# A product-key memory stage: threshold transposes in the idle accumulator, queries copied by VectorE

## The chip, the cores and the metric

The kernel runs on one core of one Trainium2 chip. The metric is the device time of one execution in microseconds (us). Before the change it is 4694.03 us, the median of 3 runs (4688.71 to 4697.84).

## The reference

A two-layer tower works on 128 images of 64 tokens with 64 channels, 8192 tokens in all: a convolution with a state scan, then a product-key memory with attention, a linear recurrence and a mixture of experts, with a layer norm behind each. The change is in the product-key memory alone (`_L0_ffn_ref`). For each of its 8 heads it computes

```python
q = (x @ Wq).reshape(b, n, HEADS, DIM) * DIM ** (-0.5)
kv_scores, indices = _pk(x, Wq_pk, pk_keys)      # two lists of 64 scores; top 16 of their 4096 sums; softmax
k = jnp.einsum('bnhk,bnhkd->bnhd', kv_scores, keys_table[ind])
v = jnp.einsum('bnhk,bnhkd->bnhd', kv_scores, values_table[ind])
sim = jnp.einsum('bihd,bjhd->bhij', q, k)        # causal attention inside each image of 64 tokens
out = jnp.einsum('bhij,bjhd->bhid', softmax(sim), v) @ Wo
```

So each token makes its own key and its own value out of 16 of 4096 table rows, and the tokens of an image then attend to each other.

## The kernel before

**Units.** The memory stage (function `memory`) handles 64 units: 8 heads times 8 blocks of 1024 tokens. It gathers nothing. For a unit it forms all 4096 sums of two scores, less a threshold of the token that lets exactly 16 pass, makes the exponential of what passes and nearly zero of the rest, and multiplies that 4096 x 1024 matrix by the table (4096 rows of a key and a value, 128 columns). The product falls into `acc[u % 2]`, one of two PSUM accumulators of 128 x 1024.

**The main stream.** The 4096 rows are 32 chunks of 128 rows, worked in 16 pairs, here called steps d = 0 to 15. For a step, VectorE adds `tile_a` (8 scores, each repeated 16 times) and `tile_b` (16 scores, repeated 8 times) into one of 6 `weight` buffers (`add_tiles`, L1073). ScalarE runs a Prelu of very steep slope over it (`bend`, L1022) and an Exp (`exp_bent`, L1029). TensorE makes the product of both chunks (`product`, L944). Step 10 has no VectorE part: its sum comes from two DMAs, the second of which accumulates, into the buffer `moved`. The tiles are broadcast loads from DRAM (`sT_all`) that the SP queue issues: `load_a` (L715, 8 per unit, 4 buffers) and `load_b` (L723, 4 per unit, 4 buffers). Tile_b 0 and 1 of the next unit are loaded as soon as step 13 of this unit is added, tile_b 2 and 3 as soon as step 15 is.

**The side work.** Each engine has its order written out by hand: beside step d or chunk g of unit u it does one piece for another unit. For unit u + 2 TensorE makes the raw scores (`raw_scores`, L843, into the PSUM tile `side`, after chunk 1), ScalarE copies them to `sT` (`copy_scores`, L985, at d = 3), SP stores them, TensorE transposes them into the PSUM tile `sims` (`similarities`, L855, after chunk 5), and VectorE selects from there in 33 small pieces (`select`), 20 on the lists and the rest on the candidates, beside its adds from d = 8 on. The last pieces write the threshold into `pack`; `denominators` adds the reciprocal of the softmax sum to it. TensorE transposes `pack` into a corner of `side` (`token_rows`, L870, after chunk 11), ScalarE copies that to `tok_rows` (`copy_rows`, L995, at d = 10), SP stores it (`store_rows`, L741), and GpSimd adds it to the stored scores by an accumulating DMA (`add_thresholds`, L800). SP waits for that before it loads the first tile_a of the unit.

For unit u TensorE makes the queries (`queries`, L880) right behind the raw scores, also into `sims`; ScalarE copies them out, scaled by 1/8, at its step 4 (`copy_queries`, L1001). The next `similarities` writes over `sims`, so it waits for that copy (`q_ready`). For unit u - 1 VectorE normalises the accumulator into `accS` at d = 5 (`normalized`, L1146), TensorE makes logits and values in `side` (after chunk 8), ScalarE copies the values at d = 8 (`copy_values`, L1008), and VectorE, ScalarE and TensorE do the softmax, the transposes of the probabilities (L915, L1162) and the attention (L928).

**Waits around the change.** `token_rows(n)` writes into the half of `side` that holds the values of unit n - 2, so it waits for `v_ready`, which ScalarE's copy of the values raises. `probs_transposed` waits for `rows_ready`, as it writes over the thresholds. All engines run through their instructions in order, and so does the SP queue.

Of the kernel before, what the change touches and what calls it, by code (L numbers as in the profile page):

```python
# [17 lines left out]
ALU = mybir.AluOpType  # L18
ACT = mybir.ActivationFunctionType
AX = mybir.AxisListType.X  # L20

P = 128
IMAGES, SEQ, D = 128, 64, 64
TOK = IMAGES * SEQ
BLK = 1024
HALF = BLK // 2
NBLK = TOK // BLK
TILES = BLK // P
# [17 lines left out]
D_MOVED = 10  # L46
STEEP = 1e36
J_RAW, J_SIMS, J_LOGITS, J_ROWS, J_PROBST, J_ATTEND = 1, 5, 8, 11, 18, 24
A_RAW, A_Q, A_V, A_PROBS, A_ROWS_OUT, A_OVER = 3, 4, 8, 9, 10, 10
V_ACC, V_LOGITS, V_PROBST, V_DEN, V_Y = 5, 9, 14, 15, 1  # L50
LIST_STEPS, FINAL_STEPS = 20, 10
SELECT_STEPS = LIST_STEPS + 1 + FINAL_STEPS + 2
SELECT_AT = [8 + 16 * n // SELECT_STEPS for n in range(SELECT_STEPS)]
# [499 lines left out]
def memory(core):  # L553
    nc, ins = core.nc, core.inputs
    hT, H, ident = core.hT, core.H, core.ident
    with ExitStack() as scope:
# [140 lines left out]
        with nc.Block() as block:  # L697
# [129 lines left out]
            def _(pe):  # L827
                mm = nc.tensor.matmul

                def raw_scores(v):  # L830

                    if v >= 4:
                        pe.wait_ge(q["y_ready"], v - 3)
                    elif v == 3:
                        pe.wait_ge(q["rows_ready"], 2)
                    elif v == 2:
                        pe.wait_ge(q["rows_ready"], 1)
                    elif v == 1:
                        pe.wait_ge(q["sT_ready"], 1)
                    for c in range(2):  # L840
                        cc = slice(c * HALF, (c + 1) * HALF)
                        for part in range(2):
                            last = mm(side[:, cc], score_w[:, part, v // NBLK, :], hT[:, columns(v)][:, cc],  # L843
                                      start=part == 0, stop=part == 1)
                    last.then_inc(q["raw_ps"], 1)
# [12 lines left out]
                def token_rows(n):  # L858

                    if n < UNITS:  # L860
                        pe.wait_ge(q["thr_ready"], n + 1)
                    if n > 0:
                        pe.wait_ge(q["rden_ready"], n)
                    if n >= 2:
                        pe.wait_ge(q["v_ready"], n - 1)
                    elif n == 1:
                        pe.wait_ge(q["sT_ready"], 3)
                    else:
                        pe.wait_ge(q["sT_ready"], 2)
                    nc.tensor.transpose(side[0:2 * TILES, HALF:HALF + P], pack[:].rearrange("p a t -> p (a t)"), ident[:]  # L870
                                        ).then_inc(q["rows_ps"], 1)

                def queries(v):
# [34 lines left out]
                def probs_transposed(w):  # L908
                    pe.wait_ge(q["probs_ready"], w + 1)
                    pe.wait_ge(q["v_ready"], w + 1)  # L910
                    pe.wait_ge(q["rows_ready"], min(w + 3, UNITS + 1))
                    for t in range(TILES):
                        at = (t % 2) * HALF + (t // 2) * SEQ
                        for i in range(2):
                            last = mm(side[half(i ^ (t % 2)), at:at + SEQ], probs[half(i), t, :],  # L915
                                      ident[half(i), half(i)], start=True, stop=True)
                    last.then_inc(q["probsT_ps"], 1)
# [14 lines left out]
                def product(u, c):  # L932
                    d, low = divmod(c, 2)
                    i, jp = pair(d)
                    k = u * PAIRED + d
                    if low == 0:
                        pe.wait_ge(q["w_ready"], k + 1)
                    if c % PER_Q == 0 and u % NBLK == 0:
                        pe.wait_ge(table_in[c // PER_Q], 16 * (u // NBLK + 1))
                    if c == 0 and u >= 2:  # L940
                        pe.wait_ge(q["acc_scaled"], u - 1)
                    for half in range(2):
                        cc = slice(half * HALF, (half + 1) * HALF)
                        last = mm(acc[u % 2][:, cc], table[:, jp, i, low, :], buffer(u, d)[:, low, cc],  # L944
                                  start=c == 0, stop=c == CHUNKS - 1)
                    if low == 1:
                        last.then_inc(q["w_used"], 1)
# [27 lines left out]
            @block.scalar  # L975
            def _(act):
                a = nc.scalar

                def copy_scores(v):

                    act.wait_ge(q["raw_ps"], v + 1)
                    if v > 0:
                        act.wait_ge(q["sT_out"], v * 16)
                        act.wait_ge(q["sims_ps"], v)
                    a.copy(sT[:], side[:]).then_inc(q["sT_ready"], 1)  # L985

                def exp_over(v):
                    act.wait_ge(q["exp_in"], v + 1)
                    a.activation(over_exp[:], over[:], ACT.Exp, bias=-SHIFT).then_inc(q["exp_done"], 1)

                def copy_rows(n):
                    act.wait_ge(q["rows_ps"], n + 1)
                    if n > 0:
                        act.wait_ge(q["rows_out"], 16 * n)
                    a.copy(tok_rows[:], side[0:2 * TILES, HALF:HALF + P]).then_inc(q["rows_ready"], 1)  # L995

                def copy_queries(v):
                    act.wait_ge(q["q_ps"], v + 1)
                    if v > 1:
                        act.wait_ge(q["logits_ps"], v - 1)  # L1000
                    a.activation(qT[:, v % 2], sims[0:D].rearrange("p t k -> p (t k)"), ACT.Copy,  # L1001
                                 scale=float(D) ** -0.5).then_inc(q["q_ready"], 1)

                def copy_values(w):
                    act.wait_ge(q["v_ps"], w + 1)
                    if w > 0:
                        act.wait_ge(q["y_ps"], w)
                    a.copy(values[:, :, 0:D], side[:, HALF:BLK].rearrange("p (t d) -> p t d", t=TILES)  # L1008
                           ).then_inc(q["v_ready"], 1)

                def exp_probs(w):
                    act.wait_ge(q["logits_ready"], w + 1)
                    a.activation(probs[:], probs[:], ACT.Exp).then_inc(q["probs_ready"], 1)

                def bend(k):

                    u, d = divmod(k, PAIRED)
                    if d == D_MOVED:
                        act.wait_ge(q["moved_sum"], 32 * (u + 1))
                    else:  # L1020
                        act.wait_ge(q["sum_dve"], sums(u, d))
                    a.activation(buffer(u, d)[:], buffer(u, d)[:], ACT.Prelu, alpha=STEEP  # L1022
                                 ).then_inc(q["bent"], 1)

                def exp_bent(k):

                    act.wait_ge(q["bent"], k + 1)
                    u, d = divmod(k, PAIRED)
                    a.activation(buffer(u, d)[:], buffer(u, d)[:], ACT.Exp, bias=-SHIFT  # L1029
                                 ).then_inc(q["w_ready"], 1)  # L1030

                copy_scores(0)
                copy_scores(1)
                exp_over(0)
                copy_rows(0)
                for u in range(UNITS):
                    for d in range(PAIRED):
                        k = u * PAIRED + d
                        bend(k)
                        if k > 0:  # L1040
                            exp_bent(k - 1)
                        if d == A_RAW and u + 2 < UNITS:
                            copy_scores(u + 2)
                        if d == A_Q:
                            copy_queries(u)
                        if d == A_V and u > 0:
                            copy_values(u - 1)
                        if d == A_PROBS and u > 0:
                            exp_probs(u - 1)
                        if d == A_ROWS_OUT:  # L1050
                            copy_rows(u + 1)
                        if d == A_OVER and u + 1 < UNITS:
                            exp_over(u + 1)
                exp_bent(UNITS * PAIRED - 1)
                copy_values(UNITS - 1)
                exp_probs(UNITS - 1)

            @block.vector
            def _(dve):
# [73 lines left out]
                def denominators(v):  # L1133
# [3 lines left out]
                    dve.wait_ge(q["rows_ps"], v + 1)  # L1137
                    v_.reciprocal(pack[:, 1], den[:]).then_inc(q["rden_ready"], 1)

                def normalized(w):  # L1140

                    dve.wait_ge(q["w_used"], (w + 1) * PAIRED)
# [40 lines left out]
                for u in range(UNITS):  # L1183
                    for d in range(PAIRED):
                        if d != D_MOVED:
                            add_tiles(u, d)
                        for n in range(SELECT_STEPS):
                            late, at = divmod(SELECT_AT[n], PAIRED)
                            v = u + (1 if late else 2)
                            if at == d and v < UNITS:  # L1190
                                select(n, v)
                        if d == V_ACC and u > 0:
                            normalized(u - 1)
                        if d == V_LOGITS and u > 0:
# [830 lines left out]
```

## Time and profile before

| | |
|---|---|
| time, median of 3 | 4694.03 us |
| profiled execution: its time / its span | 4713.86 us / 4712.0 us |
| TensorE matmul busy | 4469.3 us, 95% |
| VectorE busy | 4249.6 us, 90% |
| ScalarE busy | 4117.3 us, 87% |
| GpSimd busy | 286.6 us, 6% |
| DMA, mean over the span | 157 GB/s |
| granted TensorE clock, mean | 0.97 |

The memory stage takes the stretch from some 200 us to 4200 us of the span. In a row of instructions the columns are line, engine, operation, output and inputs with their shapes, count, then busy time and the mean duration of one in ns, then the idle time of the engine before them with what ended it. PE is TensorE's matmul, PEld its weight load, DVE VectorE, ACT ScalarE, POOL GpSimd, SPq the queue of DMA issues.

### The profile page before, as it was taken

How to read it: one execution, taken by the hardware profiler on the slowest of the kernel's cores; microseconds unless marked ns; L12 is line 12 of the kernel's file. 1: busy time of each engine (PE TensorE's matmuls, PEld its weight loads, DVE VectorE, ACT ScalarE, POOL GpSimd, SP SyncE). 2: the span in 40 equal slices, each digit the busy share in tenths (PEclk: the TensorE clock that was granted, in tenths of full speed). 3: DMA queues.
4: the chain of work that ended last, by engine and by line, in shares of the span. 5: the costliest groups of instructions: out<-in, count | busy, mean ns of one | idle time of the engine just before them, and what ended most of it. 6: DMA issues, size and time to landing. Idle time of an engine off the chain costs nothing. (4 is left out here: it accounts for less than half of the span.)

```text
span 4712.0 us, 62397 instructions
## 1 busy us (share of the span) xinstructions
PE 4469.3 (95%) x20999; PEld 2215.6 (47%) x20999; DVE 4249.6 (90%) x12247; ACT 4117.3 (87%) x2831; POOL 286.6 (6%) x313
## 2 busy tenths in 40 slices
PE   8499999999999999999999999999999999978798
PEld 7344444444444444444444444444444444447454
DVE  7699999999999999999999999999999999857577
ACT  4299999999999999999999999999999999966011
POOL 0000000000000000000000000000000000000011
PEclk8599999999999999999999999999999999988899
DMA  8366667677766676667766766666776766610564
GB/s 216 86 161 157 157 161 166 155 163 170 177 151 155 157 174 153 155 153 183 166 156 158 168 159 157 156 163 163 165 166 158 173 157 156 153 46 1 195 240 173
DMA packets 230069, 739.69 MB, mean 157 GB/s; under 512 B 25537, under 2 KB 59666, under 8 KB 220402
## 3 DMA queue, kind: packets, MB, share of 16 engines
q1 hardware_dynamic: 205170, 649.17, 53.3%
q0 software_dynamic: 24320, 86.00, 11.1%
q8 instruction: 166, 2.72, 0.3%
q14 instruction: 157, 1.29, 0.1%
q10 hardware_dynamic: 256, 0.52, 0.1%
HBM read 698.89 MB, written 70.26 MB: 163 GB/s over the span
## 5 line engine op out<-in xcount | busy, mean ns | idle before, releaser
L944 PE MATMUL acc<-weight,table 128*128 128x512 f32 x7680 | 3394.2, 596 | 22.4 <-ACT weight L1029 22.4
L1073 DVE TENSOR_TENSOR weight<-tile_a,tile_b 128x2048 f32<-128x2048 f32 x960 | 2213.8, 2306 | 146.9 <-DMA tile_a<-sT_all 69.1
L944 PEld LDWEIGHTS acc<-weight,table 128*128 128x128 f32 x7680 | 1434.9, 190 | 1704.4 <-issue 1652.6
L1022 ACT ACTIVATE weight<-weight 128x2048 f32<-128x2048 f32 x960 | 1824.1, 1900 | 75.3 <-DVE weight L1073 72.5
L1029 ACT ACTIVATE weight<-weight 128x2048 f32<-128x2048 f32 x960 | 1821.7, 1898 | 0.0
L944 PE MATMUL acc<-moved,table 128*128 128x512 f32 x512 | 230.2, 592 | 0.0
L1875 DVE SCALAR_TENSOR_TENSOR gated<-ps_h,nb,gateB 128x1024 f32<-128x1024 f32 x128 | 158.5, 1279 | 76.5 <-PE ps_h L1727 65.9
L1086 DVE MATCH_REPLACE8 rest<-listed,sims 128x64 f32<-128x64 f32 x1024 | 207.7, 215 | 0.0
L1090 DVE MATCH_REPLACE8 rest<-listed,rest 128x64 f32<-128x64 f32 x1024 | 202.5, 209 | 0.0
L810 POOL DMA_DIRECT2D moved<-sT_all x128 | 107.6, 984 | 1070.3 <-DMA moved<-sT_all 1068.8
L1084 DVE MAX8 listed<-sims 128x8 f32<-128x64 f32 x1024 | 159.0, 218 | 9.2 <-PE sims L855 6.8
L823 POOL TENSOR_TENSOR H<-H,y 128x512 f32<-128x512 f32 x64 | 81.4, 1272 | 1288.6 <-DVE y L1173 1288.6
L1088 DVE MAX8 listed<-rest 128x8 f32<-128x64 f32 x1024 | 154.3, 213 | 4.5
L944 PEld LDWEIGHTS acc<-moved,table 128*128 128x128 f32 x512 | 97.3, 190 | 122.5 <-issue 122.2
L1727 PE MATMUL ps_h<-hT,w 128*128 128x512 f32 x512 | 138.2, 412 | 4.4 <-DVE gated L1875 4.4
L800 POOL DMA_DIRECT2D sT_all<-rows_all x64 | 51.4, 804 | 1428.5 <-DMA rows_all<-tok_rows 1405.4
L1740 PE MATMUL ps_o<-gated,w 128*64 128x512 f32 x512 | 123.8, 605 | 0.0
L1022 ACT ACTIVATE moved<-moved 128x2048 f32<-128x2048 f32 x64 | 122.0, 1906 | 0.0
L1727 PEld LDWEIGHTS ps_h<-hT,w 128*128 128x128 f32 x512 | 93.0, 192 | 61.5 <-DVE gated L1875 26.4
L1029 ACT ACTIVATE moved<-moved 128x2048 f32<-128x2048 f32 x64 | 121.5, 1898 | 0.0
L1080 DVE TENSOR_REDUCE listed<-rest 128x4 f32<-128x256 f32 x256 | 107.1, 418 | 4.5
L1086 DVE MATCH_REPLACE8 cand_rest<-final,cand 128x80 f32<-128x80 f32 x512 | 109.9, 226 | 0.0
(229 smaller groups left out, 3429.7 us busy)
## 6 DMA issues: line engine op xcount, KB each, us to landing
tile_a<-sT_all SPq DMA_DIRECT2D x512, 512.0 KB, 8.5
tile_b<-sT_all SPq DMA_DIRECT2D x256, 512.0 KB, 8.8
moved<-sT_all SPq DMA_DIRECT2D x128, 512.0 KB, 7.8
moved<-sT_all POOLq DMA_DIRECT2D x128, 512.0 KB, 8.5
gateB<-gates_dram SPq DMA_DIRECT2D x64, 1024.0 KB, 5.9
sT_all<-sT SPq DMA_DIRECT2D x64, 512.0 KB, 6.0
rdenB<-rows_all SPq DMA_DIRECT2D x64, 512.0 KB, 13.4
table_sorted<-in_table SPq DMA_DIRECT2D x16, 1024.0 KB, 13.7
```

Source lines behind the costliest of these rows:

```text
L810: pool.dma_start(moved[:, low], spread(sT_all[u % 3, NK + i * A_ROWS:NK + (i + 1) * A_ROWS, :], 0, B_ROWS), accum_op=ALU.add).then_inc(q[" ...
L944: last = mm(acc[u % 2][:, cc], table[:, jp, i, low, :], buffer(u, d)[:, low, cc], start=c == 0, stop=c == CHUNKS - 1)
L1022: a.activation(buffer(u, d)[:], buffer(u, d)[:], ACT.Prelu, alpha=STEEP).then_inc(q["bent"], 1)
L1029: a.activation(buffer(u, d)[:], buffer(u, d)[:], ACT.Exp, bias=-SHIFT).then_inc(q["w_ready"], 1)
L1073: v_.tensor_tensor(weight[n % RING][:], spread(tile_a[i % A_RING][:], 1, 2), tile_b[:, 2 * jp:2 * jp + 2], ALU.add).then_inc(q["sum_dve"], 1)
L1084: s.did(v_.max(out[:, 0:8], source))
L1086: s.did(v_.match_replace(rest_a, out[:, 0:8], source, -BIG))
L1088: s.did(v_.max(out[:, 8:16], rest_a))
L1090: s.did(v_.match_replace(rest_b, out[:, 8:16], rest_a, -BIG))
L1727: last = nc.tensor.matmul(ps_h[i][:, cc], w1[:, part, 2 * g + i, :], hT[:, b * BLK + half * HALF:b * BLK + (half + 1) * HALF], start=part ...
L1740: last = nc.tensor.matmul(ps_o[i * D:(i + 1) * D, cc], w2[:, 2 * g + i, :], gated[(2 * n + i) % HID_RING][:, cc], start=g == 0, stop=g == ...
L1875: v.scalar_tensor_tensor(gated[(2 * n + i) % HID_RING][:], ps_h[i][:], nb1[:, 2 * g + i:2 * g + i + 1], gateB[n % GATE_RING][:, i, :], ALU ...
```

## The change

It has two parts.

1. `token_rows(n)` puts its transpose into `acc[n % 2]`, the accumulator that `normalized` has just read and that the next unit's product will write. It waits for `acc_scaled` and for the earlier `rows_ready` in place of `v_ready`; `product` waits for `rows_ready` before its first chunk; `probs_transposed` no longer does. The first `raw_scores` wait for `sT_ready` alone.
2. `copy_queries` moves from ScalarE, step 4, to VectorE, step 6, behind that step's add and its pieces of selection; the activation becomes a `tensor_scalar`.

```diff
                     if n >= 2:
-                        pe.wait_ge(q["v_ready"], n - 1)
-                    elif n == 1:
-                        pe.wait_ge(q["sT_ready"], 3)
-                    else:
-                        pe.wait_ge(q["sT_ready"], 2)
-                    nc.tensor.transpose(side[0:2 * TILES, HALF:HALF + P], pack[:].rearrange("p a t -> p (a t)"), ident[:]
+                        pe.wait_ge(q["acc_scaled"], n - 1)
+                    if n > 0:
+                        pe.wait_ge(q["rows_ready"], n)
+                    nc.tensor.transpose(acc[n % 2][0:2 * TILES, 0:P], pack[:].rearrange("p a t -> p (a t)"), ident[:]
                                         ).then_inc(q["rows_ps"], 1)
...
                 def probs_transposed(w):
-                    pe.wait_ge(q["rows_ready"], min(w + 3, UNITS + 1))
...
                 def product(u, c):
+                    if c == 0:
+                        pe.wait_ge(q["rows_ready"], u + 1)
...
-                    a.copy(tok_rows[:], side[0:2 * TILES, HALF:HALF + P]).then_inc(q["rows_ready"], 1)
-
-                def copy_queries(v):
-                    act.wait_ge(q["q_ps"], v + 1)
-                    if v > 1:
-                        act.wait_ge(q["logits_ps"], v - 1)
-                    a.activation(qT[:, v % 2], sims[0:D].rearrange("p t k -> p (t k)"), ACT.Copy,
-                                 scale=float(D) ** -0.5).then_inc(q["q_ready"], 1)
+                    a.copy(tok_rows[:], acc[n % 2][0:2 * TILES, 0:P]).then_inc(q["rows_ready"], 1)
...
-                        if d == A_Q:
-                            copy_queries(u)
...
+                def copy_queries(v):
+                    dve.wait_ge(q["q_ps"], v + 1)
+                    if v > 1:
+                        dve.wait_ge(q["logits_ps"], v - 1)
+                    v_.tensor_scalar(qT[:, v % 2], sims[0:D].rearrange("p t k -> p (t k)"), float(D) ** -0.5, None,
+                                     ALU.mult).then_inc(q["q_ready"], 1)
...
+                        if d == V_Q:
+                            copy_queries(u)
                         if d == V_ACC and u > 0:
                             normalized(u - 1)
```

`V_Q` is 6, `A_Q` was 4.

## Rows read from the trace of the kernel before

**Rows 1.** Windows: busy us (count) per engine, clock, DMA share, GB/s.
```profile
400.00:4000.00 3600.00, 3551.97 (x15908) 1654.27 (x15907) 3429.12 (x10448) 3544.61 (x2208) 219.00 (x233) 1.00 0.69 162
```

**Rows 2.** Waits, 400 to 4000 us: total us, times, longest.
```profile
PE side L870 <- ACT values L1008: 47.0, 47, 2.0
ACT weight L1022 <- DVE weight L1073: 50.7, 48, 2.1
DVE weight L1073 <- DMA tile_a<-sT_all: 62.4, 56, 2.5
DVE weight L1073 <- DMA tile_b<-sT_all: 53.7, 58, 2.4
DVE weight L1073 <- PE acc L944: 1.8, 2, 1.2
```

**Rows 3.** Timeline of VectorE across two units: start, duration, instruction, idle before.
```profile
1993.45 2.27 DVE L1073 TENSOR_TENSOR weight<-tile_a,tile_b 128x2048 f32<-128x2048 f32 x1
...
2009.63 2.28 DVE L1073 TENSOR_TENSOR weight<-tile_a,tile_b 128x2048 f32<-128x2048 f32 x1
...
2016.56 2.29 DVE L1073 TENSOR_TENSOR weight<-tile_a,tile_b 128x2048 f32<-128x2048 f32 x1 [2.36 <-DMA tile_b<-sT_all]
...
2031.12 1.20 DVE L1146 TENSOR_TENSOR accS<-acc,rdenB 128x1024 f32<-128x1024 f32 x1
2032.24 2.28 DVE L1073 TENSOR_TENSOR weight<-tile_a,tile_b 128x2048 f32<-128x2048 f32 x1
...
2035.81 2.28 DVE L1073 TENSOR_TENSOR weight<-tile_a,tile_b 128x2048 f32<-128x2048 f32 x1
...
2056.12 2.27 DVE L1073 TENSOR_TENSOR weight<-tile_a,tile_b 128x2048 f32<-128x2048 f32 x1
```

**Rows 4.** Timeline of the SP queue between the same units.
```profile
1995.75 1.16 SPq L723 DMA_DIRECT2D tile_b<-sT_all  x2
1997.96 1.94 SPq L715 DMA_DIRECT2D tile_a<-sT_all  x3
2003.42 1.16 SPq L723 DMA_DIRECT2D tile_b<-sT_all  x2
```

**Rows 5.** Windows: that stretch of loads.
```profile
1998.00:2016.00 18.00, 18.00 (x74) 8.09 (x73) 15.16 (x46) 18.00 (x11) 1.27 (x1) 1.00 1.03 242
```

**Rows 6.** Timeline of VectorE and the SP queue at a later unit.
```profile
2552.15 2.27 DVE L1073 TENSOR_TENSOR weight<-tile_a,tile_b 128x2048 f32<-128x2048 f32 x1
...
2559.86 1.80 SPq L715 DMA_DIRECT2D tile_a<-sT_all  x3
...
2573.81 2.44 DVE L1073 TENSOR_TENSOR weight<-tile_a,tile_b 128x2048 f32<-128x2048 f32 x1 [1.06 <-DMA tile_b<-sT_all]
```

**Rows 7.** Groups of instructions by line: busy us, mean ns of one.
```profile
L1001 ACT ACTIVATE qT<-sims 64x1024 f32<-64x1024 f32 x64 | 64.2, 1004 | 0.0
L1162 DVE COPY probsT<-side 128x512 f32<-128x512 f32 x64 | 43.6, 682 | 8.3 <-PE side L915 8.3
L493 DVE TENSOR_SCALAR conv<-padded,taps 128x1024 f32<-128x1024 f32 x8 | 6.0, 744 | 10.4 <-ACT padded L445 10.4
```

**Rows 8.** Timeline of TensorE and ScalarE, same units, and one late one.
```profile
2002.23 5.31 PE L944 MATMUL acc<-weight,table 128*128 128x512 f32 x12
...
2023.26 1.50 PE L843 MATMUL side<-hT,score_w 128*128 128x512 f32 x4
...
2026.25 0.99 ACT L985 COPY sT<-side 128x1024 f32<-128x1024 f32 x1
...
2032.38 1.04 PE L855 MATMUL sims<-ident,sT 128*128 128x128 f32 x8
...
2046.78 0.27 PE L870 MATMUL side<-ident,pack 128*16 128x128 f32 x1 [1.54 <-ACT values L1008]
...
2054.26 0.24 ACT L995 COPY tok_rows<-side 16x128 f32<-16x128 f32 x1
...
4091.90 0.27 PE L870 MATMUL side<-ident,pack 128*16 128x128 f32 x1 [2.64 <-ACT values L1008]
```

More of the change, by code:

```diff
@@ L48 @@
 J_RAW, J_SIMS, J_LOGITS, J_ROWS, J_PROBST, J_ATTEND = 1, 5, 8, 11, 18, 24
-A_RAW, A_Q, A_V, A_PROBS, A_ROWS_OUT, A_OVER = 3, 4, 8, 9, 10, 10
-V_ACC, V_LOGITS, V_PROBST, V_DEN, V_Y = 5, 9, 14, 15, 1
+A_RAW, A_V, A_PROBS, A_ROWS_OUT, A_OVER = 3, 8, 9, 10, 10
+V_ACC, V_Q, V_LOGITS, V_PROBST, V_DEN, V_Y = 5, 6, 9, 14, 15, 1
 LIST_STEPS, FINAL_STEPS = 20, 10
@@ L833, in raw_scores @@
                         pe.wait_ge(q["y_ready"], v - 3)
[L834 to L839, printed above, removed]
+                    elif v > 0:
+                        pe.wait_ge(q["sT_ready"], v)
                     for c in range(2):
```

## The prediction

> **What bounds the kernel now.** I read the windows first, to see whether one engine is the limit of the memory stage. It isn't plain: in 400 to 4000 us, at a granted clock of 1.00, TensorE is busy 3551.97 of 3600 us, ScalarE 3544.61, VectorE 3429.12 [rows 1]. TensorE and ScalarE look like the limit and VectorE like the one with room. So I read next, in the waits, what each idles for, since an engine that sets the pace waits for no other engine. TensorE idles 47.0 us, all of it at the thresholds' transpose, for ScalarE's copy of the values. ScalarE idles 50.7 us, for VectorE's adds. VectorE idles 62.4 us for tile_a and 53.7 us for tile_b, both DMAs, and only 1.8 us for TensorE [rows 2]. The waits point one way: TensorE follows ScalarE, ScalarE follows VectorE, VectorE follows the loads. The wait for tile_b comes once a unit, 58 times, so a unit takes 3600 / 58 = 62.07 us, of which VectorE spends (62.4 + 53.7) / 58 = 2.00 us on loads and 60.07 us on its own instructions and the small gaps between them. TensorE's own work is 62.07 - 47.0 / 58 = 61.26 us a unit.
>
> The third question decides the case: what are the loads released by? In the timeline the add of step 13 ends at 1993.45 + 2.27 = 1995.72 us, and the queue issues two tile_b at 1995.75; the next three tile_a follow at 1997.96, and two more tile_b at 2003.42, behind step 15 [rows 3, 4]. From 1998 to 2016 us the DMA engines are full, at 242 GB/s [rows 5], and the add of step 2 starts at 2016.56, having waited 2.36 us for tile_b [rows 3]. So this is a loop of VectorE with itself: step 13 releases seven tiles, they come 20.84 us later, and from there VectorE works without waiting until step 13 of this unit ends at 2058.39 us, 41.83 us later [rows 3]. Does ScalarE's part (thresholds, accumulated, then tile_a) set those 20.84 us? At a later unit tile_a was released 5.44 us behind step 13 (2554.42 to 2559.86) instead of 2.24, and step 2 came after 19.39 us (2573.81), not later but sooner [rows 6, 3, 4]. So no: the queue is full with tile_b anyway.
>
> **The transposes.** They are as many as before, with one row of work each (0.27 us). The wait for the values goes: 47.0 us of TensorE in this stretch [rows 2], 47.0 / 58 = 0.81 us a unit. The new waits are old events: the accumulator was read at 2031.12 + 1.20 us, the transpose comes at 2046.78 [rows 3, 8]; the previous thresholds' copy lies a unit back; the next unit's first product comes more than 20 us behind the copy at 2054.26 [rows 8]. What hides the gain is that TensorE is third in the row of followers. I book 0 for it, with 0.81 us a unit as its other end (that is, TensorE the limit), and what is late next is below.
>
> **The queries, ScalarE's side.** It sheds a copy of 1004 ns [rows 7], 0.90 us where the next instruction starts before this one has ended. It already waits 50.7 us for VectorE's adds [rows 2]: the 0.90 us become more of that waiting. Booked at 0.
>
> **The queries, VectorE's side.** The trace has no such instruction on VectorE, so it is bounded. From below: a `tensor_scalar` of 1024 elements out of SBUF takes 744 ns. From above: a copy of 512 elements out of PSUM takes 682 ns [rows 7], and twice that, 1364 ns, is more than 1024 can need, as a part of the 682 is fixed. Between them stands the normalisation, which reads the same 1024 elements per partition out of PSUM: it takes 1.20 us, and the next add starts 1.12 us after it [rows 3]. I take 1.12 us until the next add, from the nearest row, as source, count and type are the same; the ends, less the same overlap of 0.08 us, are 0.66 and 1.28 us.
>
> The two rates differ by the source. The Trainium skill ("VectorE: DVE Perf Modes", section "Why PSUM operands drop a tier") says that an fp32 operand in PSUM leaves VectorE at its basic rate, since PSUM has only one read port for it. By that rule the cost would be the 1.12 us and not the 0.66 us. The trace agrees in its rows of 682 and 744 ns, though for other instructions.
>
> **Where it lands.** The copy stands behind the add of step 6, ahead of the add at 2035.81, in the 41.83 us in which VectorE never waits [rows 3]. Nothing covers it. Behind it in VectorE's order are steps 7 to 13, thus also the release of the next seven tiles. So the loop is 62.07 + 1.12 = 63.19 us. It runs through 62 units (in the last two TensorE, which has fewer other things to do, isn't held by it): 62 x 1.12 = 69.4 us; by the ends of the bound it would be 41 and 79 us.
>
> **What is late next.** The transposes of the similarities need the queries out of `sims`. They started at 2032.38, behind ScalarE's copy. Now the copy ends about 2035.81 + 1.12 = 2036.93, 20.4 us behind step 2 (2016.56) instead of 15.8: TensorE waits there, and its place against VectorE shifts by 4.6 us once, not per unit, for its 61.26 us fit in 63.19. Each unit then shows 63.19 - 61.26 = 1.9 us of waiting at that transpose, in place of 0.81 at the other. Is anything behind TensorE now late? The raw scores ended at 2024.76, 7.62 us of TensorE ahead of the transposes, and ScalarE took them at 2026.25 [rows 8]. After the change they end at 20.4 + 61.26 - 7.62 = 74.0 us behind step 2, which is 10.8 us in the next unit, and ScalarE wants them at 9.7: it waits 1.1 us, about what it has shed. The weight slot that VectorE needs for step 1 is free once the product of step 11 ends, two thirds through the row that starts at 2002.23, at 2005.8; the add comes at 2009.63 [rows 8, 3]: 3.8 us of margin, and TensorE's shift past the vanished wait of 1.54 us [rows 8] is 3.1. Tight, but it holds; booked at 0, with 0.6 us a unit as the other end. ScalarE's own loop with TensorE has 60.2 us of work and fits.
>
> At the end of the stage TensorE's shift of 4.6 us stays, less the waits at the transposes that go (1.5 us and 2.64 [rows 8]): +0.5 us. **The sum**: 69.4 + 0.5 = 69.9, less some 1 us for the first units, whose loads start irregularly (an allowance, not read from a row) = 69 us, on the profiled execution 4713.86 + 69 = 4783 (its span 4712.0 is 1.9 us less). The profiled execution is 19.83 us above the median of the runs; 69 us on the median 4694.03 gives **4763 us**, 1.5% slower.
>
> **The rivals.**
> - *The engine with the most busy time was the limit.* For it: 98.7% of TensorE and 98.5% of ScalarE, and both get lighter. Against it: neither releases VectorE or its loads. It would need VectorE's 2.00 us of load waits to shrink by 1.12 + 0.81. Then a unit takes 61.26 us: 62 x 0.81 = 50 us less, 4644. Chance 0.06.
> - *The load waits absorb the copy*, as they would if tiles came at a time that VectorE doesn't set. For it: 2.00 > 1.12. Against it: the release behind steps 13 and 15, and rows 6. Time 4694. Chance 0.06.
> - *The copy runs at the SBUF rate*: 62 x 0.66 = 41 us, 4735. Chance 0.08.
> - *TensorE's later place binds VectorE.* One mechanism: the slot for step 1. If the shift at that place is over 3.8 us instead of 3.1, the excess is paid in each unit; with the full 4.6 us it is 0.8 less what the following tile_b wait hides, some 0.6 us: 62 x 0.6 = 37 us more, 4800. Chance 0.14.
>
> **How the numbers follow.** The forecast has 0.66, with its own range 4740 to 4785: the copy by 0.1 us either way, and the load waits, 2.00 us a unit with single ones up to 2.5 [rows 2], drawing a mean that differs by up to 0.2 us. The range that leaves 2 in 10 out is 4720 to 4800: outside lie the first two rivals (0.12) and the far half of the last. 0.2% is 9.4 us, about what a measurement of this kernel can tell from no change: faster 0.06, same 0.06, slower 0.88.
>
> **What would show it.** Right: adds of step 2 in successive units 63.2 us apart; a `tensor_scalar` row of about 1.2 us on VectorE with no wait before it; TensorE's wait for the values gone, and some 110 us of waiting at the similarities' transposes for the queries' copy; VectorE's waits for tiles still about 2 us a unit. Wrong: those waits down to under 1 us a unit with the period under 62.5 (the absorbing rival); VectorE waiting for TensorE's products in every unit (the last one); a row of 0.75 us.

## The result

The changed kernel takes 4758.99 us (median of 4 runs, 4755.28 to 4765.58) against 4694.39 us for the kernel before: 1.013 times as long, 95% interval 1.0115 to 1.0144, thus 61 us slower by the ratio (54 to 68); the two medians by themselves are 65 us apart. The forecast was 4763. The profiled execution after took 4765.58 us (span 4763.8), against 4713.86 before.

The page of the changed kernel begins so; TensorE and ScalarE have lost share to before, VectorE has gained 74 us:

```profile
span 4763.8 us, 62466 instructions
PE 4494.6 (94%) x20999; PEld 2231.7 (47%) x20999; DVE 4323.5 (91%) x12311; ACT 4068.1 (85%) x2767; POOL 301.4 (6%) x313
```

The same window as in [rows 1], then the waits of the same stretch as in [rows 2] (total us, times, longest):

```profile
400.00:4000.00 3600.00, 3525.24 (x15690) 1644.16 (x15689) 3450.56 (x10369) 3450.05 (x2119) 229.95 (x229) 0.99 0.68 160
```

```profile
PE sims L851 <- DVE qT L1130: 74.7, 46, 3.8
ACT sT L980 <- PE side L839: 104.7, 54, 4.5
ACT weight L1010 <- DVE weight L1059: 39.2, 48, 2.4
DVE weight L1059 <- DMA tile_a<-sT_all: 47.7, 39, 3.2
DVE weight L1059 <- DMA tile_b<-sT_all: 36.2, 46, 2.1
DVE weight L1059 <- PE acc L939: 8.5, 16, 1.6
DVE probsT L1155 <- PE side L908: 3.5, 11, 0.9
```

The 47.0 us for ScalarE's copy of the values [rows 2] are gone. TensorE now waits at the similarities for VectorE's copy of the queries, and, what is new, ScalarE waits 104.7 us for the raw scores that TensorE makes behind that. VectorE's waits for tiles have fallen from 116.1 to 83.9 us, and it waits a little for TensorE.

VectorE around the moved copy (timeline; this answers to the middle of [rows 3]), and the side engines in the same unit:

```profile
1801.78 2.28 DVE L1059 TENSOR_TENSOR weight<-tile_a,tile_b 128x2048 f32<-128x2048 f32 x1
1805.35 1.21 DVE L1130 TENSOR_SCALAR qT<-sims 64x1024 f32<-64x1024 f32 x1
1806.48 2.27 DVE L1059 TENSOR_TENSOR weight<-tile_a,tile_b 128x2048 f32<-128x2048 f32 x1
...
1796.23 1.49 PE L839 MATMUL side<-hT,score_w 128*128 128x512 f32 x4
1797.76 1.02 ACT L980 COPY sT<-side 128x1024 f32<-128x1024 f32 x1 [1.88 <-PE side L839]
1806.70 1.06 PE L851 MATMUL sims<-ident,sT 128*128 128x128 f32 x8 [1.19 <-DVE qT L1130]
```

The copy waits for nothing and the next add starts 1.13 us after it. TensorE stands until 1806.70, and ScalarE takes the raw scores the moment they are there, having stood 1.88 us.

### The profile page after: what moved, and what is told of

It reads as the page before. It is cut to its first block and busy times, and to the rows that moved or that the text cites. A ratio compares the mean times of both kernels' runs of the same rounds, so it can differ in the third digit from the quotient of the medians.

```text
span 4763.8 us, 62466 instructions
## 1 busy us (share of the span) xinstructions
PE 4494.6 (94%) x20999; PEld 2231.7 (47%) x20999; DVE 4323.5 (91%) x12311; ACT 4068.1 (85%) x2767; POOL 301.4 (6%) x313
## 5 line engine op out<-in xcount | busy, mean ns | idle before, releaser
L980 ACT COPY sT<-side 128x1024 f32<-128x1024 f32 x64 | 64.9, 1014 | 136.8 <-PE side L839 136.8
L823 POOL TENSOR_TENSOR H<-H,y 128x512 f32<-128x512 f32 x64 | 95.9, 1498 | 1278.3 <-DVE y L1166 1278.3
L851 PE MATMUL sims<-ident,sT 128*128 128x128 f32 x512 | 77.8, 302 | 83.1 <-DVE qT L1130 82.0
L851 PEld LDWEIGHTS sims<-ident,sT 128*128 128x128 f32 x512 | 62.8, 154 | 131.0 <-issue 129.2
```

The lines of the kernel that those rows point to most:

```text
L851: last = nc.tensor.transpose(sims[:, t, :], sT[:, t * P:(t + 1) * P], ident[:])
```

## The experiments

Four runs and more were timed of each kernel, beside runs of the kernel before on the same chip. The chips differ by some 15 us, so the ratios count; in us they are put on 4694.

| kernel | ratio to before (95%) | us |
|---|---|---|
| the change | 1.0130 (1.0115 to 1.0144) | +61 |
| transposes alone | 0.9974 (0.9962 to 0.9985) | -12 |
| queries alone | 1.0141 (1.0122 to 1.0160) | +66 |
| change, 64 columns copied at step 6 | 1.0020 (1.0007 to 1.0032) | +9 |
| change, all copied at step 4 | 1.0062 (1.0046 to 1.0079) | +29 |
| change, 64 columns copied at step 4 | 0.9920 (0.9900 to 0.9940) | -38 |
| before, one more read on VectorE | 1.0113 (1.0092 to 1.0133) | +53 |
| transposes alone, one more read | 1.0088 (1.0066 to 1.0109) | +41 |
| before, tile_b ahead of the third tile_a | 0.9904 (0.9889 to 0.9920) | -45 |
| change, that order | 0.9973 (0.9962 to 0.9984) | -13 |
| transposes alone, that order | 0.9878 (0.9859 to 0.9896) | -57 |
| change with the copy at step 4, that order | 0.9880 (0.9863 to 0.9897) | -56 |
| before, thresholds copied at step 9 | 0.9911 (0.9893 to 0.9929) | -42 |

### Which part loses

The transposes alone: the first part of the diff, with `copy_queries` left on ScalarE at step 4.

> Only the thresholds' transposes move into the idle accumulator; the queries stay with ScalarE at step 4. Theory 'VectorE and its loads set the pace': TensorE's 47 us of waiting for the values go, but TensorE is a follower and the time stays, 4684 to 4704 us. Rival 'TensorE was the limit and the copy on VectorE hid the gain': 62 x 0.81 = 50 us faster, 4644 us.

Measured 0.9974: 12 us faster, thus 4682 us, just below the theory's stretch and far from the rival's. Its waits, TensorE and VectorE:

```profile
PE sims L851 <- ACT qT L996: 18.3, 35, 1.5
DVE weight L1068 <- DMA tile_b<-sT_all: 54.8, 49, 2.3
DVE weight L1068 <- DMA tile_a<-sT_all: 30.7, 49, 2.5
```

The waits for tile_a have halved from the 62.4 us of [rows 2], though no load was touched. The theory left no room for that. Nor were the thresholds earlier (the table at the end of the section on the loads), so why these waits are shorter stays open.

The queries alone: the second part, with the transposes left in `side` behind the copy of the values.

> Only the queries' copy moves to VectorE, step 6; the transposes stay in side and wait for the values. Theory 'VectorE sets the pace': the whole of the loss is here, 4750 to 4770 us, as with both parts. Rival 'the transposes brought a gain that the copy eats': without it up to 50 us more, about 4800 us.

Measured 1.0141: the loss is all in this part, as the theory said; the transposes bring 5 us beside it, inside the intervals.

### Time on VectorE, or the late place

The moved copy did two things at once: it put 1.2 us on VectorE, and it came later than ScalarE's, so that TensorE stood. Four kernels separate them, in a square of full or small copy at step 6 or 4.

```diff
-                    v_.tensor_scalar(qT[:, v % 2], sims[0:D].rearrange("p t k -> p (t k)"), float(D) ** -0.5, None,
+                    v_.tensor_scalar(qT[:, v % 2, 0:SEQ], sims[0:D].rearrange("p t k -> p (t k)")[:, 0:SEQ], float(D) ** -0.5, None,
```

> The changed kernel, but VectorE copies only 64 of the 1024 columns of the queries (the others stay zero, so the attention is computed from wrong queries); place, waits and order are those of the change. Theory 'the 1.12 us of VectorE are the loss': some 0.2 us stay of 1.2, so 62 x 1.0 = 60 us come back, 4690 to 4705 us. Rival 'the late place is the loss, as TensorE waits for the queries and shifts everything behind it': 4750 to 4765 us.

Measured 1.0020. The small copy takes 0.2 us of the 1.2 (its group of instructions, then the waits):

```profile
L1130 DVE TENSOR_SCALAR qT<-sims 64x64 f32<-64x64 f32 x64 | 13.1, 205 | 0.0
```

```profile
PE sims L851 <- DVE qT L1130: 44.2, 43, 4.6
ACT sT L980 <- PE side L839: 76.7, 53, 3.2
```

Most of the loss is back, by the theory. But it stays 22 us above the transposes alone, and the two waits behind TensorE stay as well. So I moved the full copy.

```diff
-V_ACC, V_Q, V_LOGITS, V_PROBST, V_DEN, V_Y = 5, 6, 9, 14, 15, 1
+V_ACC, V_Q, V_LOGITS, V_PROBST, V_DEN, V_Y = 5, 4, 9, 14, 15, 1
```

> The changed kernel with VectorE's copy of the queries at step 4 instead of 6, thus before TensorE comes to the similarities. Theory 'time on VectorE, and beside it a small price of the late place' (the run with 64 columns left 10 us over the kernel before and 23 over the transposes alone, of which its own 0.2 us explain 62 x 0.13 = 8): TensorE's waits at the similarities and the drops of its clock go, and some 10 us come back, 4745 to 4752 us. Rival 'only the time on VectorE counts': as the change, 4755 to 4762 us. Rival 'the place is the loss': under 4715 us.

Measured 1.0062, 32 us below the change where 10 were expected. The waits, all that TensorE's matmuls and ScalarE have, and VectorE's for tiles:

```profile
PE acc L939 <- ACT weight L1017: 38.5, 99, 0.4
ACT weight L1010 <- DVE weight L1059: 120.5, 117, 2.1
DVE weight L1059 <- DMA tile_b<-sT_all: 65.1, 56, 2.2
DVE weight L1059 <- DMA tile_a<-sT_all: 18.2, 22, 2.2
```

This is the picture that the forecast had in mind: everyone follows VectorE, each step waits a little for the engine ahead. ScalarE no longer waits for TensorE, and VectorE does so once, for 0.3 us.

> The changed kernel, VectorE copying only 64 of 1024 columns of the queries (the rest stay zero), at step 4: neither the time nor the late place. It closes the square with the change (both: 1.013 of before), the full copy at step 4 (time alone: 1.006) and the small copy at step 6 (place alone: 1.002). Theory 'time and place each cost, and add up': 1.002 less the 0.007 between the two full copies, 0.995 to 0.998 of before, as the transposes alone (0.997). Rival 'the place costs only where VectorE is also longer': 1.001 to 1.003.

Measured 0.9920, below what either theory said. VectorE's waits for tiles:

```profile
DVE weight L1059 <- DMA tile_b<-sT_all: 54.5, 52, 2.5
DVE weight L1059 <- DMA tile_a<-sT_all: 17.7, 25, 2.4
```

With this run the square is full: the time costs 67 us at step 4 (0.9920 to 1.0062) and 52 at step 6; the place costs 47 us with the small copy and 32 with the full one. And the corner with neither, where the transposes have moved, ScalarE is 0.9 us lighter and VectorE has 0.2 us more, is 38 us faster than before.

### VectorE's time by itself

The kernel before gets a `tensor_scalar` of the same size out of the accumulator, whose result is overwritten at once.

```diff
+                    s.did(v_.tensor_scalar(accS[0:D], acc[w % 2][0:D], float(D) ** -0.5, None, ALU.mult))
+                    s.settle()
                     v_.tensor_tensor(accS[:], acc[w % 2][:], rdenB[:], ALU.mult).then_inc(q["acc_scaled"], 1)
```

> The kernel before, with one more tensor_scalar of 64 x 1024 out of PSUM on VectorE just ahead of the normalisation at step 5 (its result is overwritten by the normalisation); ScalarE keeps the queries and nothing waits for the new instruction but VectorE itself. Theory 'VectorE's time in the stretch without waits is the loss': 62 x 1.17 = 72 us less what the load waits give back, 4745 to 4766 us. Rival 'the late queries are the loss': no change, 4694 us.

Measured 1.0113, 53 us, in the expected stretch: time on VectorE costs by itself, though nobody needs the result. It costs 53 of the 72 us that it adds. VectorE's waits for tile_a have come down too, from 62.4 us to:

```profile
DVE weight L1073 <- DMA tile_a<-sT_all: 24.4, 31, 1.8
```

> The transposes in the idle accumulator, the queries still with ScalarE at step 4, and one more read of 64 x 1024 out of PSUM on VectorE ahead of the normalisation at step 5. Against the full copy on VectorE at step 4 (1.006 of before) it differs by ScalarE's 0.9 us alone. Theory 'ScalarE's relief brings time back through earlier thresholds': 1.008 to 1.011. Rival 'ScalarE follows, its relief is worth nothing': 1.005 to 1.007.

Measured 1.0088 (1.0066 to 1.0109), against 1.0062 (1.0046 to 1.0079) for the copy at step 4. The intervals overlap, so what ScalarE's 0.9 us are worth while VectorE is long is not settled; between the two kernels with a short VectorE (0.9974 and 0.9920) the difference is some 25 us.

### The loads: what sets the 20.84 us

In all kernels above the waits for tile_a had moved though the loads had not. In the forecast they hung on VectorE alone. Two edits test the loop from its other side. The first changes only the order in the SP queue:

```diff
                     load_a(u, 1)
-                    load_a(u, 2)
                     load_b(u, 2)
                     load_b(u, 3)
+                    load_a(u, 2)
                     load_a(u, 3)
```

> The kernel before, with tile_b 2 and 3 queued ahead of the third tile_a, which step 4 alone needs; the same loads. Theory 'VectorE with its loads is the loop that sets the pace': the wait for tile_b at step 2, 0.91 us a unit, goes, as these tiles land 2.2 us sooner; TensorE and ScalarE (61.3 us a unit) then set the pace: 62 x 0.65 = 40 us less, 4650 to 4670 us. Rival 'TensorE and ScalarE already set it': no change, 4690 to 4700 us.

> The changed kernel with tile_b 2 and 3 queued ahead of the third tile_a. Theory: VectorE's own 61.2 us a unit now bind, so the wait for tile_b, 0.71 us a unit, comes back nearly whole: 62 x 0.6 = 37 us less than the change, 4715 to 4730 us. Rival 'TensorE's late place binds as well': less than half of that, over 4740 us.

> The transposes in the idle accumulator, the queries with ScalarE, and tile_b 2 and 3 queued ahead of the third tile_a. Theory: VectorE no longer waits for them, and TensorE, without the wait for the values, runs at its own 61.26 us a unit: 4645 to 4662 us, up to 10 us below the same order without the transposes moved. Rival 'the two gains are one': the same as with the order alone.

Measured 0.9904, 0.9973 and 0.9878, thus 4649, 4681 and 4637 us: all three below their stretches. Beside the change the gain is 74 us, twice what was expected. In the kernel before with this order, VectorE waits for tile_a alone of its tiles, and TensorE's wait for the values has all but gone by itself:

```profile
PE side L870 <- ACT values L1008: 1.1, 2, 1.0
DVE weight L1073 <- DMA tile_a<-sT_all: 98.7, 57, 3.2
```

The waits for tile_a have grown. The thresholds are now late against VectorE: ScalarE copies them 2.7 us ahead of the end of step 13 instead of 4.1, and tile_a, which waits for them, is released 5.1 us behind it instead of 2.2 (medians of the units).

TensorE is now nearly full, and with the transposes moved as well it has no gap left. The two windows, first with the order alone, then with both; TensorE's busy time is the first number behind the length:

```profile
400.00:4000.00 3600.00, 3593.09 (x16111) 1674.56 (x16110) 3444.52 (x10586) 3581.32 (x2237) 335.81 (x236) 1.00 0.69 163
400.00:4000.00 3600.00, 3599.89 (x16178) 1685.53 (x16177) 3458.85 (x10628) 3594.96 (x2246) 337.61 (x237) 1.00 0.70 164
```

TensorE is the limit in both. There is little left for the transposes to give: of the wait for the values 1.1 us remained with the order alone, and 6.9 us of idle time in all. The measured difference is 12 us (0.9878 against 0.9904), and the intervals overlap, so that the transposes count here is not shown.

> The changed kernel with the queries' copy at step 4 and tile_b 2 and 3 queued ahead of the third tile_a. VectorE then has some 61.2 us of its own and waits only for tile_a, 0.3 us or more; TensorE's own are 61.0 to 61.3. Theory: 0.988 to 0.994 of before, not below the 0.988 of the kernel that leaves the queries with ScalarE, since TensorE's own work is the floor of both. Rival 'ScalarE's relief gives it room': under 0.986.

Measured 0.9880, the same as with the queries on ScalarE: TensorE is full again, 3599.48 us of 3600, and which engine copies the queries at step 4 is then worth nothing. The place still is: the full copy at step 6 with the same order is at 0.9973.

```profile
400.00:4000.00 3600.00, 3599.48 (x16174) 1683.52 (x16174) 3522.02 (x10681) 3545.18 (x2186) 336.64 (x237) 1.00 0.70 164
```

The second edit makes the thresholds earlier in the kernel before, and nothing else: `A_ROWS_OUT` is 9 for 10.

> The kernel before with ScalarE's copy of the thresholds at step 9 instead of 10, 3.6 us earlier; the accumulating DMA of GpSimd then ends before the first tile_b of the next unit is asked for. Theory 'this DMA, when it overlaps the first loads, delays them, and ScalarE running ahead of VectorE is what gave time back': the first two tile_b land at 7.5 us instead of 8.4 behind step 13, waits for tile_a fall from 1.1 to 0.4 us a unit, 0.990 to 0.995 of before. Rival 'the landing varies for another reason': 0.998 to 1.002.

Measured 0.9911, 42 us faster, as the theory said. VectorE's waits, then, from the view of tile_b, the time from issue to landing in this kernel, and last the same in the kernel before:

```profile
DVE weight L1073 <- DMA tile_b<-sT_all: 46.8, 51, 2.1
DVE weight L1073 <- DMA tile_a<-sT_all: 17.3, 26, 1.9
```

```profile
DMA to landing us min/median/max: 4.3/7.8/12.9
```

```profile
DMA to landing us min/median/max: 4.2/8.8/13.0
```

In the kernel before, GpSimd's accumulating DMA is issued here, and this is its time to landing:

```profile
1993.74 0.80 POOL L800 DMA_DIRECT2D sT_all<-rows_all  x1 [21.83 <-DMA rows_all<-tok_rows]
```

```profile
DMA to landing us min/median/max: 3.9/4.2/5.9
```

It lands at about 1997.9, behind the issue of tile_b at 1995.75, and the queue issues tile_a at 1997.96 [rows 4]: tile_a waits for it. So it is in all 58 units of the stretch. The thresholds' store stands 3.86 us ahead of the first tile_b in this unit (1991.89); in one unit of the kernel with step 9 it is 6.08 us ahead:

```profile
2029.99 0.32 SPq L741 DMA_DIRECT2D rows_all<-tok_rows  x1
2036.07 1.16 SPq L723 DMA_DIRECT2D tile_b<-sT_all  x2
2037.33 2.89 SPq L715 DMA_DIRECT2D tile_a<-sT_all  x3
```

The waits for tile_a fall from 62.4 us to 17.3, and tile_b lands 1.0 us sooner in the median. The unit shown is better than most: in the median of the 58 units the copy of the thresholds is 1.0 us earlier against step 13, and in only 5 of them has the accumulating DMA landed when tile_b is asked for, where the expectation had it so in all. The overlap is shorter, 1.3 us instead of 2.2, and not gone.

An earlier accumulating DMA does two things. It overlaps tile_b less, and it releases tile_a sooner. tile_b does not depend on the thresholds and is ahead of tile_a in the queue; what it shares with them are the DMA engines. The Trainium skill ("DMA: Bandwidth & Descriptors", section "Issuing engines are not separate DMA queues") says that DMAs of different issuing engines run on the same 16 engines and interleave; the two medians agree with that. The single units speak for the overlap too. In 54 of the 58 units of the kernel before, the accumulating DMA is issued ahead of tile_b, and the first tile_b lands 6.20 us behind the end of step 13 (mean). In the other 4 it is issued just behind tile_b, and the first tile_b lands at 4.45 us; tile_a is released at 5.4 to 5.8 us there instead of 2.2, and still lands no later (10.41 us against 10.63). So a release over 3 us later cost nothing in these units, while the overlap went with 1.75 us of tile_b. No run changes one of the two alone, so their shares stay open.

The table has the same reading for eight kernels, taken from the timelines of all units between 400 and 4000 us, in us from the end of step 13's add: when ScalarE copies the thresholds and when the accumulating DMA lands (medians), then the two parts of a unit (means). The 20.84 us of the forecast were those of one unit; the mean is 19.75.

| kernel | thresholds copied | accumulation landed | step 13 to step 2 | step 2 to step 13 |
|---|---|---|---|---|
| before | -4.10 | 2.21 | 19.75 | 42.20 |
| transposes alone | -4.09 | 2.30 | 19.34 | 42.08 |
| the change | -4.09 | 2.18 | 19.45 | 43.38 |
| change, all copied at step 4 | -4.78 | 1.52 | 19.17 | 43.22 |
| change, 64 columns at step 4 | -4.78 | 1.53 | 19.07 | 42.22 |
| change, 64 columns at step 6 | -3.54 | 2.84 | 19.61 | 42.34 |
| before, one more read | -4.78 | 1.48 | 19.13 | 43.39 |
| before, thresholds at step 9 | -5.10 | 1.34 | 18.99 | 42.20 |

The last column shows VectorE's own time: it is 1.0 to 1.2 us longer in the three kernels with a full copy or read, and nowhere else. The column before it shows the loads: where the thresholds are earlier, it is 0.6 to 0.8 us shorter. With the transposes alone and with the change it is 0.3 to 0.4 us shorter too, though the median of the thresholds is in its old place there; that is explained only in part (see the rivals below).

## Why the prediction was right, and where it was wrong

**What held.** The view that VectorE with its loads sets the pace, read from who waits for whom against the busy shares: the added read, the order of the loads and the square all bear it out. The copy's price: 1206 ns was measured for it against 1.20 taken from the normalisation, and 1.13 us until the next add against 1.12. The rule of the Trainium skill that an fp32 PSUM source keeps VectorE at its basic rate ("VectorE: DVE Perf Modes", "Why PSUM operands drop a tier") held for this instruction too; it is not the 744 ns of the copy out of SBUF [rows 7]. The term of 62 x 1.12 = 69 us was of the right size: where nothing else differs, 1.0 us of that copy cost 67 us at step 4 and 52 at step 6. The place of the new wait at the similarities was right; it is 74.7 / 57 = 1.3 us a unit, not 1.9.

**What was wrong.** Two terms that I booked at 0 were not, and they nearly cancelled, which is luck.

- *ScalarE's relief and the transposes*: 0 predicted, -38 us measured (small copy at step 4, with 0.2 us of VectorE in it); 12 of them come with the transposes alone, for a reason that stays open. The step that failed is the one on [rows 6]: tile_a released 3.2 us later in one unit did not make VectorE later, and from this I concluded that ScalarE's part does not set the 20.84 us. That unit is one of the 4 in which the accumulating DMA was issued behind tile_b instead of ahead of it: tile_a was later, but tile_b was unhindered, its first landing 4.2 us behind step 13. It answers for a later release, and not for an earlier one. The run with the thresholds at step 9 shows that an earlier one, by 1.0 us, is worth 42 us. A ScalarE that is lighter and does not wait for TensorE reaches its step 10 sooner against VectorE's step 13, and has the same effect: in the full copy at step 4 it is 0.7 us sooner, and the waits for tile_a are 18.2 us.
- *TensorE's later place*: 0 predicted with 0.6 us a unit as the other end, +32 us measured beside the full copy. The margin of the weight slot nearly held: VectorE waits 8.5 us for it in all, and 3.5 us for the probabilities' transposes, together 12 / 57 = 0.2 us a unit against the 0.6 of the rival, and a part of the 32. What I had worked out and then not followed is ScalarE's wait for the raw scores: I had it at 1.1 us a unit, "about what it has shed"; it is 104.7 / 57 = 1.8. It puts ScalarE's thresholds back to where they were against step 13 (4.09 us ahead in the median, 4.10 before, 4.78 with the copy at step 4), so part of the relief of the first point is spent again: from step 13 to step 2 it was 19.75 us before, 19.17 with the copy at step 4, and is 19.45 in the change. How the 32 us divide between these two was not measured.

Along the sides of the square the change is -38 + 67 + 32 = 61 us; the forecast had 0 + 69 + 0. The total came out near because the first and the last nearly cancel, and a change that brought only one of the two would have been misjudged by 30 to 40 us. The same shows in what I said would be seen: load waits "still about 2 us a unit" were 83.9 / 57 = 1.5, and the adds of step 2 were 62.84 us apart in the mean, not 63.2. Nor does the unit of the forecast add up to the period it was used for: 20.84 + 41.83 = 62.67 us, where the mean unit before has 62.0.

**The other rivals.** That TensorE and ScalarE were the limit falls with the added read, which costs them nothing. That the load waits absorb the copy is half alive: they give back some 0.5 us a unit. In part that comes through the thresholds: in 21 of the 57 units of the changed kernel, and in none before, the accumulating DMA is issued over 2.4 us ahead of the end of step 13, and there the first add of the unit waits 0.3 us in the mean instead of 1.1. The rest is not explained.

## What to carry to other kernels

Where three engines are busy within 4% of each other, ask which one waits for none of the others; work moved onto that one costs most or all of its duration (here three quarters to all), though its busy share is the lowest. But an engine that nobody seems to wait for may still release a DMA, so before its relief or delay is booked at nothing, follow each of its products to the queue it feeds; a shift of the thresholds by 1 us was worth some 40 us here. And before moving work, look at the order in the queue: two lines swapped in it brought 45 us, and with that done it no longer mattered which engine copied the queries at step 4.

## What the runs showed of the hardware

TensorE's granted clock dropped to 0.50 (1.2 GHz of 2.4) for 3.4 or 6.8 us in 14 places of the changed kernel between 400 and 4000 us, each in or right behind a wait at the similarities of 1.9 to 3.8 us; other waits of 2.1 us had no drop behind them. The kernel before has one such drop in this stretch, behind a wait of 1.99 us for the values, and twelve other waits of 1.5 to 2.0 us without one. One drop of the changed kernel, in the timeline and in three windows around it:

```profile
2498.88 1.40 PE L851 MATMUL sims<-ident,sT 128*128 128x128 f32 x8 [2.31 <-DVE qT L1130]
```

```profile
2496.00:2499.00 3.00, 0.69 (x3) 0.15 (x2) 2.96 (x12) 3.00 (x3) 0.00 (x0) 1.00 1.05 153
2499.50:2502.90 3.40, 3.40 (x9) 1.85 (x7) 3.26 (x6) 3.08 (x3) 0.00 (x0) 0.50 1.05 265
2503.00:2506.00 3.00, 3.00 (x8) 1.33 (x7) 2.93 (x18) 3.00 (x2) 0.00 (x0) 1.00 0.54 165
```

And the one of the kernel before:

```profile
3720.92 0.29 PE L870 MATMUL side<-ident,pack 128*16 128x128 f32 x1 [1.99 <-ACT values L1008]
```

```profile
3721.10:3724.40 3.30, 3.30 (x5) 1.25 (x5) 3.23 (x15) 3.30 (x3) 0.00 (x0) 0.50 0.01 2
```

The transposes at 2498.88 took 1.40 us instead of 1.06. The full copy at step 4, where TensorE's waits are 0.4 us at most, has no drop in the stretch. The 14 drops last 54.6 us together, which is at most 27 us of TensorE's work (an estimate, at half the clock); how much of the 32 us of the late place is theirs was not separated.
